# Filler products beside the late work of a recurrence, a first product on two row halves of TensorE, and the router's transpose ahead of the others

### Which function is being tuned?

```python
def _L0_ffn_ref(x, Wr, br, ln_g, ln_b, W1, b1, W2, b2):      # x: 1024 tokens of 64, 8 experts
    logits = xt @ Wr + br                                     # the router
    probs = softmax(logits); top_p, top_idx = top_k(probs, 2)
    weights = top_p / top_p.sum(-1)
    xn = (xt - mu) * rsqrt(var + 1e-5)
    xe = xn[None] * ln_g[:, None] + ln_b[:, None]
    h = gelu(einsum('end,edh->enh', xe, W1) + b1)             # first product, H = 256
    y = einsum('enh,ehd->end', h, W2) + b2                    # second product
    out = (weights * y[top_idx]).sum()

def _L1_conv_ref(x, w1, b1, w2, b2, w3, b3):                  # 3x3 taps on 16x16 images, in 4 groups of channels
    for i in range(4): A[..., 16*i:16*i+16] = conv1x1(A, w1) + b1
    A = relu(A)
    for i in range(4): A[..., 16*i:16*i+16] = conv3x3(A, w2) + b2
    A = relu(A)
    for i in range(64): A[..., i] = conv1x1(A, w3) + b3
    return A + x

def _L1_ffn_ref(...):                                         # 256 recurrent steps, batch 4
    for t in range(256):
        i, f, g, o = gates(x_t, h)                            # f is not used
        c = h * c + i * g
        h = o * tanh(c)

x = x + _L0_conv_ref(_ln_c(x), ...)                           # a memory trained over 16 steps
t = t + _L0_ffn_ref(_ln_t(t), ...)
x = x + _L1_conv_ref(_ln_c(x), ...)
t = t + _L1_ffn_ref(_ln_t(t), ...)
```

### Which lines change?

Four things change. Fillers now also follow the steps with late work, one to six of them, of 256 or 512 columns, and they write columns 64 to 127 of the array's output instead of 0 to 63. The late experts' work is regrouped: both first products of an expert in one step, the next expert's spread in the next, the second product in the third. The experts' first product has its two halves of 128 outputs on two row halves of the array, with weights and tokens laid out twice over the partitions, and its weights are loaded from memory in that layout (a further 512 KB). The router's input is transposed by itself, before the normalized tokens, which are now written twice side by side ahead of their transposes.

```diff
--- before.py
+++ after.py
@@ -40,7 +40,7 @@
 NORM3 = POST + 4
...
 
-AFTER = (8, 14, 10, 4, 0, 20, 4, 28)
+AFTER = (8, 8, 10, 3, 0, 20, 4, 28)
 L2B, L2A, L1B, L1A = range(4)
...
 SQ = float(np.sqrt(3.0 * RT2PI * KAPPA))
@@ -84,10 +84,10 @@
         gsel = sb("gsel", [3, 3, 128])
...
         br = sb("br", [128, E])
-        lng = sb("lng", [D, E])
+        lng = sb("lng", [128, E])
         lnb = sb("lnb", [D + 1, E])
         w1 = sb("w1", [D + 1, E, H])
-        w1g = sb("w1g", [128, E, H])
+        w1g = sb("w1g", [128, E, 128])
         b1p = sb("b1p", [128, E * HC])
...
         b2 = sb("b2", [E, D])
@@ -260,9 +260,9 @@
                                 (c1p[:, :, :], "c1p", "ld_c1"), (c1last[:, :], "c1last", "ld_c1"),
...
                                 (Ps[0], "memw", "ld_m"), (xs[:, :, :], "x", "ld_xs"),
-                                (lng[:, :], "lng", "ld_w1"), (lnb[:, :], "lnb", "ld_w1"), (w1[:, :, :], "w1", "ld_w1"),
+                                (lng[:, :], "lng", "ld_w1"), (lnb[:, :], "lnb", "ld_w1"), (w1[:, :, :], "w1", "ld_w1"), (w1g[:, :, :], "w1g", "ld_w1"),
                                 (w2[:, :, :, :], "w2", "ld_w2"), (b2[:, :], "b2", "ld_w2"),
-                                (wr[D:128, :], "wr", "ld_r"), (br[:, :], "br", "ld_r"), (notfirst[:, :], "notfirst", "ld_r"),
+                                (wr[0:D, :], "wr", "ld_r"), (br[:, :], "br", "ld_r"), (notfirst[:, :], "notfirst", "ld_r"),
                                 (w3[:, :], "w3", "ld_3"), (b3[:, :], "b3", "ld_3"), (cb2[:, :], "cb2", "ld_3"),
...
                                 (cw[:, :, :, :], "cw", "ld_cw")):
@@ -281,12 +281,11 @@
             nc.gpsimd.memset(pads[:, :, :], 0.0)
...
             for t in (*img, *zim):
-                nc.gpsimd.memset(t[:, :, :], 0.0)
-            nc.gpsimd.memset(x2A[:, :], 0.0)
-            nc.gpsimd.memset(w1g[:, :, :], 0.0).then_inc(sem("cleared"), 1)
+                ins = nc.gpsimd.memset(t[:, :, :], 0.0)
+            ins.then_inc(sem("cleared"), 1)
             pool.wait_ge(sem("cleared"), 1)
-            pool.wait_ge(sem("ld_w1"), 48)
-            nc.gpsimd.tensor_tensor(w1g[0:D, :, :], w1[0:D, :, :], wide(lng[:, :], H), ALU.mult).then_inc(sem("w1g"), 1)
+            pool.wait_ge(sem("ld_w1"), 64)
+            nc.gpsimd.tensor_tensor(w1g[:, :, :], w1g[:, :, :], wide(lng[:, :], 128), ALU.mult).then_inc(sem("w1g"), 1)
 
...
                 nc.gpsimd.tensor_tensor(ktokP[:, n, :, :], mid(KK[:, n, 0:D], B), wide(mb, D), ALU.mult).then_inc(sem("ktok"), 1)
@@ -554,23 +553,30 @@
                     ins.then_inc(sem("f_y"), 1)
...
 
-            pe.wait_ge(sem("ld_w1"), 48)
+            pe.wait_ge(sem("ld_w1"), 64)
             for k in range(E * HC):
...
             busy(AFTER[1], 7)
-
-
             pe.wait_ge(sem("XT"), 1)
             for n in range(NT):
+                ins = nc.tensor.transpose(bk[0:D, 6 + n // 4, (n % 4) * 128:(n % 4 + 1) * 128], xn[:, n, :], ident)
+                if n % 4 == 3:
+                    ins.then_inc(sem("XT_ps"), 1)
+            busy(AFTER[3], 1)
+
+            pe.wait_ge(sem("XT"), 2)
+            for n in range(NT):
+                if n == 4:
+                    pe.wait_ge(sem("XT"), 3)
                 ins = nc.tensor.transpose(bk[:, 2 + n // 4, (n % 4) * 128:(n % 4 + 1) * 128], XT[:, 2 * (n % 4) + n // 4, :], ident)
...
             for n in range(NT):
-                ins = nc.tensor.matmul(bk[:, 0, n * E:(n + 1) * E], t1T[64:128, place(n):place(n) + 128], wr[64:128, :],
+                ins = nc.tensor.matmul(bk[:, 0, n * E:(n + 1) * E], t1T[0:D, n * 128:(n + 1) * 128], wr[0:D, :],
                                        start=True, stop=True)
...
             pe.wait_ge(sem("x2A"), 2)
@@ -579,12 +585,12 @@
 
...
 
+                if g >= 2:
+                    pe.wait_ge(sem("hT"), g * HC - 2)
                 for c in range(HC):
-                    k = g * HC + c
-                    if k >= 4:
-                        pe.wait_ge(sem("hT"), k - 3)
-                    nc.tensor.matmul(bk[:, 4 + k % 4, 0:width(g)], w1g[:, g % E, c * 128:(c + 1) * 128],
-                                     x2A[:, tokens(g)], start=True, stop=True).then_inc(sem("hid_ps"), 1)
+                    r = slice(c * D, (c + 1) * D)
+                    nc.tensor.matmul(bk[:, 4 + (g * HC + c) % 4, 0:width(g)], w1g[r, g % E, :], x2A[r, tokens(g)],
+                                     start=True, stop=True).then_inc(sem("hid_ps"), 1)
 
...
 
@@ -701,20 +707,23 @@
                 return nc.tensor.matmul(bk[row:row + D, 2 * (s // CH % 2) + k, c:c + B], lvh[:, g, :], hist[:, s, :],
...
 
-            def late_expert(e, j):
-
-                if j < 2:
-                    if e == 0 and j == 0:
-                        pe.wait_ge(sem("t3T_far"), 1)
-                    else:
-                        pe.wait_ge(sem("hT"), (2 * E + e) * HC + j)
-                    nc.tensor.matmul(bk[:, 5, 0:256], w1g[:, e, j * 128:(j + 1) * 128], x2A[:, tokens(2 * E)], start=True,
+            def late_up(e):
+
+                if e == 0:
+                    pe.wait_ge(sem("t3T_far"), 1)
+                pe.wait_ge(sem("late_sp"), e + 1)
+                pe.wait_ge(sem("hT"), (2 * E + e) * HC)
+                for c in range(HC):
+                    r = slice(c * D, (c + 1) * D)
+                    nc.tensor.matmul(bk[:, 5 + c, 0:256], w1g[r, e, :], x2A[r, tokens(2 * E)], start=True,
                                      stop=True).then_inc(sem("hid_ps"), 1)
-                if j == 1:
-                    if e:
-                        pe.wait_ge(sem("late_sp"), e)
-                    nc.tensor.matmul(bk[:, 6, 0:256], sel[:, e * 128:(e + 1) * 128], W3[:, tokens(2 * E)], start=True,
-                                     stop=True).then_inc(sem("spread"), 1)
+
+            def late_spread(e):
+
+                if e:
+                    pe.wait_ge(sem("hT"), (2 * E + e) * HC - 1)
+                nc.tensor.matmul(bk[:, 5 if e else 6, 0:256], sel[:, e * 128:(e + 1) * 128], W3[:, tokens(2 * E)], start=True,
+                                 stop=True).then_inc(sem("spread"), 1)
 
...
 
@@ -760,12 +769,16 @@
             def late(s):
...
                 m = s - LATE
-                if 0 <= m < 3 * E and m % 3 < 2:
-                    late_expert(m // 3, m % 3)
+                if s == 0:
+                    late_spread(0)
+                elif m < 3 * E and m % 3 == 0:
+                    late_up(m // 3)
+                elif m < 3 * E - 3 and m % 3 == 1:
+                    late_spread(m // 3 + 1)
                 elif 5 <= m < 3 * E + 3 and m % 3 == 2:
...
                 elif s == BACK:
-                    pe.wait_ge(sem("late_yT"), 1)
+                    pe.wait_ge(sem("late_sp"), E + 1)
                     for q in range(B):
...
                                                start=True, stop=True)
@@ -798,9 +811,19 @@
                     for q in range(B):
...
                     ins.then_inc(sem("t3T_ps"), 1)
-                else:
-                    return False
-                return True
+
+            def filling(s):
+
+                m = s - LATE
+                if m < 0 or s > CONV + 33:
+                    return FILL, FILL_N
+                if m < 3 * E:
+                    return (3, 5, 2 if m >= 5 else 6)[m % 3], 256
+                if s < BACK:
+                    return 1 if m % 3 == 2 else FILL, FILL_N
+                if s < CONV:
+                    return 2 if s in (BACK, NORM2 + 13, NORM2 + 15) else FILL, FILL_N
+                return FILL if s - CONV in (20, 26, 32) else 1, FILL_N
 
...
                 inputs_part(0, g)
@@ -810,9 +833,8 @@
                 recurrent(s, 0)
...
                 recurrent(s, 2).then_inc(sem("gate_o"), 1)
-                fills = FILL
-                if late(s) or LATE <= s <= BACK or CONV <= s < CONV + 34:
-                    fills = 0
+                late(s)
+                fills, n = filling(s)
                 if s % CH == 2 and s // CH == 3:
...
                 if s % CH == 2 and s // CH == 7:
@@ -821,7 +843,7 @@
                     inputs_part(s // CH + 1, s % CH // 4)
...
                 for _ in range(fills if s + 1 < S else 0):
-                    nc.tensor.matmul(bk[0:D, 7, 0:FILL_N], idle[:, 0:D], idle[:, 128:128 + FILL_N], start=True, stop=True)
+                    nc.tensor.matmul(bk[64:128, 1, 0:n], idle[:, 0:D], idle[:, 128:128 + n], start=True, stop=True)
 
...
             for n in range(NT):
@@ -927,12 +949,14 @@
             act.wait_ge(sem("b1_ps"), 1)
...
             root(3)
+            for n in range(2):
+                act.wait_ge(sem("XT_ps"), n + 1)
+                nc.scalar.copy(t1T[0:D, n * 512:(n + 1) * 512], bk[0:D, 6 + n, :]).then_inc(sem("t1T"), 1)
             table(ACT.Gelu)
...
 
-            act.wait_ge(sem("XT_ps"), 2)
-            nc.scalar.copy(t1T[64:128, 512:1024], bk[64:128, 3, :]).then_inc(sem("t1T"), 1)
```

(35 more changed lines are left out.)

### What does the profiler show before the change?

One profiled execution on the slowest core, in us unless ns is written; L12 is line 12 of the kernel. 1 busy time (PEld: TensorE's weight loads), 2 busy tenths in 40 slices (PEclk: granted clock), 3 DMA queues, 4 the chain that ended last, 5 costly groups with the idle time before them and its releaser, 6 DMA issues.

```text
span 580.7 us, 10949 instructions
## 1 busy us (share of the span) xinstructions
PE 536.3 (92%) x3837; PEld 338.9 (58%) x3837; DVE 293.2 (50%) x1366; ACT 232.7 (40%) x1124; POOL 114.4 (20%) x111
## 2 busy tenths in 40 slices
PE   7899999999999999989988999988999999999996
PEld 3688888888574446745654788744444444444443
DVE  3866666666656663343446333365444444444443
ACT  2355555555336431054533333434333333333332
POOL 7287777777210000002200000000000000000000
PEclk9799999999989999985559555599999999999998
DMA  7500000000000000000000000000000000000000
GB/s 213 215 0 2 2 1 1 1 1 2 1 1 1 2 0 1 1 0 2 1 1 2 1 2 1 1 1 2 1 1 2 2 1 1 2 1 2 2 1 19
DMA packets 2872, 7.13 MB, mean 12 GB/s; under 512 B 1404, under 2 KB 1985, under 8 KB 2625
## 3 DMA queue, kind: packets, MB, share of 16 engines
q1 hardware_dynamic: 2818, 6.44, 3.3%
HBM read 6.18 MB, written 0.26 MB: 11 GB/s over the span
## 4 chain that ended last, share of the span: by engine, by line
PE 62%; DVE 18%; ACT 13%; issue 6%; DMA 0%; DVEq 0%; ACTq 0%
PE bk L701 14%; PE bk L660 8%; DVE bk L1471 7%; ACT gi L1038 6%; DVE mem L1474 5%; ACT bk L1042 5%; PE bk L348 4%; PE bk L586 3%; PE bk L711 2%; PE bk L516 2%; PE bk L604 2%; PE bk L497 2%; PE bk L475 2%; PE bk L485 2%; PE bk L400 1%
## 5 line engine op out<-in xcount | busy, mean ns | idle before, releaser
L701 PEld LDWEIGHTS bk<-mem,lvh 65*64 65x64 f32 x1536 | 94.2, 156 | 134.3 <-DVE mem L1474 124.6
L824 PE MATMUL bk<-idle 128*64 128x512 bf16 x534 | 150.7, 389 | 0.0
L701 PE MATMUL bk<-mem,lvh 65*64 65x4 f32 x1536 | 116.7, 218 | 25.4 <-DVE mem L1474 10.6
L1471 DVE TENSOR_TENSOR_SCAN bk<-gi 64x12 f32<-64x12 f32 x256 | 52.0, 203 | 120.9 <-ACT gi L1038 118.2
L1038 ACT ACTIVATE gi<-bk 128x4 f32<-128x4 f32 x256 | 45.0, 176 | 152.1 <-PE bk L701 151.4
L1474 DVE SCALAR_TENSOR_TENSOR mem<-og,bk 64x4 f32<-64x4 f32 x256 | 38.5, 150 | 53.7 <-ACT bk L1042 53.7
L824 PEld LDWEIGHTS bk<-idle 128*64 128x64 bf16 x534 | 45.8, 113 | 17.4 <-issue 1.5
L1042 ACT ACTIVATE bk<-bk 64x4 f32<-64x4 f32 x256 | 36.6, 143 | 42.6 <-DVE bk L1471 38.7
L1478 DVE SCALAR_TENSOR_TENSOR gi<-mem,bk 64x4 f32<-64x4 f32 x255 | 39.1, 153 | 8.8
L1040 ACT ACTIVATE og<-bk 64x4 f32<-64x4 f32 x256 | 42.8, 167 | 1.2
L1128 DVE TENSOR_TENSOR mem<-mem,bk 128x256 f32<-128x256 f32 x64 | 27.0, 422 | 17.1 <-PE bk L393 11.4
(11 more groups left out here) (320 smaller groups left out, 801.6 us busy)
## 6 DMA issues: line engine op xcount, KB each, us to landing
cw<-in_cw SPq DMA_DIRECT2D x1, 3456.0 KB, 11.3
w<-in_w SPq DMA_DIRECT2D x1, 520.0 KB
mem<-in_memw SPq DMA_DIRECT2D x1, 512.0 KB, 3.7
w<-in_w SPq DMA_DIRECT2D x1, 512.0 KB
xm<-in_xm SPq DMA_DIRECT2D x1, 256.0 KB, 2.6
xs<-in_x SPq DMA_DIRECT2D x1, 256.0 KB, 4.2
out<-xs SPq DMA_DIRECT2D x1, 256.0 KB, 2.0
consts<-in_consts SPq DMA_DIRECT2D x1, 134.0 KB, 2.5
```

What stands on the lines that cost most here:

```text
L701: return nc.tensor.matmul(bk[row:row + D, 2 * (s // CH % 2) + k, c:c + B], lvh[:, g, :], hist[:, s, :], start=False, stop=True, skip_group ...
L824: nc.tensor.matmul(bk[0:D, 7, 0:FILL_N], idle[:, 0:D], idle[:, 128:128 + FILL_N], start=True, stop=True)
L1471: nc.vector.tensor_tensor_scan(c_t.rearrange("p b k -> p (b k)"), gi[0:D, 0:3 * B], gi[D:2 * D, 2:2 + 3 * B], 0.0, ALU.mult, ALU.add).then ...
```

### What were the times without the change?

| | |
|---|---|
| time, median of 2 runs | 584.58 us (583.94 to 585.22) |
| time of the profiled execution | 582.77 us |
| its span | 580.7 us |
| mean granted TensorE clock | 0.894 |
| PE busy | 536.3 us (92%) |
| DVE busy | 293.2 us (50%) |
| ACT busy | 232.7 us (40%) |

### What did the forecast say?

TensorE, at its 1.2 GHz level, was taken to bound both late stretches. The terms, 584.6 - 13 - 11 + 2 - 6 - 1 + 1, were given as about 552.6; predicted 553 us, 8 in 10 between 545 and 567.

### What happened to the run time?

Faster: a run takes 5.0% less time than it did.

The changed kernel takes 553.55 us (median of 11 runs, 552.35 to 555.67), the kernel before in the same comparison 583.41 us (median of 10 runs). The ratio is 0.950, with a 95% interval of 0.947 to 0.953. The profiled execution took 552.35 us and its span is 550.6 us, 30.1 less than before.

What follows compares the result with a forecast made beforehand.

Steps and rivals of the forecast that it cites:

- Its main mechanism: Late experts' and late convolution's stretches: fillers there hold the clock at 2.4 GHz for most of both, instead of 1.2.
- The late convolution: Recurrent steps beside the convolution: 36 steps of 1.15 to 1.25 us take about 43 us, 13 saved.
- The late experts: Recurrent steps beside the late experts: 28 steps at 1.25 us each take about 35 us, 11 saved.
- a clock that might still fall at the start: Late experts' stretch: 2 us taken off the saving for the first microseconds, where the clock may still fall.
- TensorE's crowding: Late experts' steps: halved first product, its Gelu and the fillers crowd them more, so 1.25 us each.
- The experts' main stage: TensorE is the chain there too; overlapping row halves of the first product save about 6 us.
- 6 plus 1: Experts' main stage: about 6 us saved by row halves, about 1 by the earlier router.
- 0.35 saved for 256 tokens: Main stage, first product of a half-width expert: about 0.35 us saved each if row halves overlap.
- about 6 of the 8 experts: Main stage: ScalarE's Gelus pace the beginning, so only about 6 of the 8 are counted; 6 us in the sum.
- The earlier router: Router ahead of the experts' main stage: about 1 us saved, an estimate.
- 0 to 1 us of loss: Extra weight load and wider copies: they take back about 0 to 1 us; the sum adds 1.
- 9 us net expected from the late experts: Late experts' stretch: 11 us saved, less 2 for a clock that may fall in its first microseconds.

### Why was the prediction right in its total, and where its terms were off?

The forecast was 553 us and 553.55 was measured. Its main mechanism is shown, but the closeness of the number is luck. The terms of the sum were added up wrongly: 584.6 - 13 - 11 + 2 - 6 - 1 + 1 is 556.6 us, not the 552.6 that the forecast was rounded from. And several terms were off, with misses that partly cancelled.

**Main cause: the clock.** The prediction said that TensorE ran at half speed just where no filler stood beside the late work, and that fillers there would hold the upper level. With the fillers taken out of the changed kernel again, the granted clock in the late convolution fell from 1.00 to 0.50, its 34 steps went from 38.8 back to 52.4 us, and the kernel took 576.2 us. With only the fillers added to the kernel before, those steps took 38.8 us and the recurrence 303.4 us instead of 324.0: 20.6 us, about two thirds of the 30.1 by which the profiled spans differ. Before the change, a busy TensorE (51.98 of the 54.00 us from 320 to 374 us, in the late convolution) did not keep the clock up; a busy share at the low level is made of the same products at greater length (1.15 us for four of them, 0.64 at the upper level). The Trainium skill, "TensorE: Matmul & The Clock Gate", Part 1, describes a clock gate with these two levels, released by recent activity of the engine. The traces agree on the levels: each stretch of the clock is at 0.50 or at 1.00. Fillers beside the late work don't hold the upper level in every execution: in a second trace of the same changed kernel the clock was at 0.50 from 266.7 to 273.5 us, beside the late experts, whose 24 steps took 35.9 us instead of 34.8.

**The late convolution: right.** It was put at 13 us saved, with steps of 1.15 to 1.25 us. It gave 13.8, and its steps of 1.14 us are as long as the plain ones. The parts of a step were put too low: four products take 0.64 us (at most 0.56 was expected), a filler 0.33 (0.22 was). With 0.17 of gate products they add up to the 1.14, just as long as the recurrence's own round through ScalarE and VectorE, so the late work costs these steps nothing. The norm steps between the two stretches gave 1.3 us that the sum had no term for.

**The late experts: the term that was mis-sized.** It had 11 us saved at 1.25 us a step, less 2 for a clock that might still fall at the start. In the profiled execution the clock didn't fall, and still only 6.6 us came from steps 0 to 30. Steps 1 to 25 took 34.8 us, 1.45 each, because every third step took 1.95. I blamed TensorE's crowding beforehand; it was VectorE. Its small scan, which every step waits for, took 1.00 us instead of 0.19 whenever GpSimd multiplied a late expert's hidden units (1.27 us). With GpSimd's product cut to 16 columns (the late tokens' expert weights left out) the scan took 0.19, the 24 steps 28.7 us, 1.19 each, and the kernel 548.0 us. In the kernel before, too, the scan took over 0.8 us beside most of these products, and the chain of waits runs through it in some steps (start us, us, what):

```profile
272.81 0.84 DVE bk L1471
```

But there TensorE's own late product beside it, 1.22 us long, ended at 273.91 us, and the gate products that waited for the scan's result began at 274.05. By these two times, an estimate, a short scan would have saved only about 0.1 us of that step, which took 1.9: the slower product had hidden the wait. The Trainium skill, "SBUF — State Buffer", in its section "Who interferes with whom", says that a VectorE instruction with two SBUF inputs contends with a GpSimd instruction that reads SBUF, and calls the port pair that they share an exclusive lock. The rows agree: the scan has two SBUF inputs, and it ended 0.05 us after GpSimd's product.

**The experts' main stage: right in kind, 3.8 us instead of 6 plus 1.** Row halves do overlap: a first product went from 1.72 to 1.06 us for 512 tokens and from 0.86 to 0.63 for 256. With both halves on the same 64 rows it took 1.91 and 1.06 us, and the stage 61.8 us instead of 56.3. I took 0.35 saved for 256 tokens; it was 0.23, since halving the time of the columns (0.86 to 0.43) came with a fixed 0.20 us. I also counted about 6 of the 8 experts, because ScalarE's Gelus would pace the first ones. In the kernel before they didn't: ScalarE was idle for 0.17 us before most of these Gelus, until TensorE's product ended. The first six full-width products gained almost nothing for another reason. The first three ended 2 us before the router's token weights were ready, so TensorE stood idle for 2.00 us where it had been idle for 0.22. Right behind that the clock was at 0.50 for 3.4 us, and the transposes of the weights took 1.51 us instead of 1.04 and the fourth expert's product 2.06 us, against 1.06 at the full clock; then two Gelus, 1.25 us together, stood on the chain. From the start of these transposes to the first spread it took 5.9 us, before 6.0. What is left is 2 full products at 0.66 and 8 half-width ones at 0.23: 3.2 us, and the stage behind its first spread shrank by 3.0 (36.5 to 33.5). The earlier router gave 0.7 (from the biases' products to the transposes of the weights 17.5 us before, 16.8 after), where 1 was estimated. The 56.3 us are those of an execution with short falls of the clock: with the clock at 0.50 for 10.2 us at the beginning of the stage instead of 3.4, two other traces with the same main stage have 59.1.

**The opening: not forecast.** The sum allowed 0 to 1 us of loss for the additional load and the wider copies; the pair of traces shows 4.3 us gained before the memory layer's last products. It isn't a fixed gain of the change: with the same opening these products began at 150.0, 151.6, 154.0 and 154.2 us in four traces, and at 154.3 and 152.0 with the old one. The time that the clock spends at 0.50 in the opening goes with it. In the three traces of the kernel before and of the changed opening in which it was at 0.50 for 10.2 us, from about 21 us on, the products began at 154.0, 154.2 (changed opening) and 154.3 (old opening); where it was low for 3.4 us once or twice between 8 and 29 us, at 150.0, 151.6 (changed) and 152.0 (old). So traces of like clock differ by at most 0.4 us between the openings. Whether GpSimd's shorter opening adds a microsecond or two stays open in the measured times: lengthening it again gave 556.1 against 554.2 us, with overlapping intervals.

So 9 us net expected from the late experts were 6.6, and 7 less 0 to 1 from the main stage were 3.8; 13.8 instead of 13, 1.3 from the norm steps and the lucky 4.3 of the opening made up for it. The terms together had 28.0 us saved and the two traces 30.1; the slip of 4.0 us in the addition, and a start from 584.6 us where the kernel before later had a median of 583.4, brought the forecast to the measured time.

### What carries over to other kernels?

Look at the granted clock stretch by stretch before looking at the busy share: where real work at the low level fills the engine, adding idle products to it can shorten it, and an experiment that takes them out again shows the worth in one run. When a stretch gets faster, the wait that was hidden beneath it sets its new length; search the trace before for instructions that last much longer than their twins, since here scans of 0.8 us among 0.19 us ones stood there to be seen. Count the saving of a faster product only for those iterations in which its engine is the one waited for, and look at what the engine does with the time: here the first three products ended 2 us early, TensorE stood idle, and the clock fell just behind. And add up the sum a second time: a slip can make a forecast look better than its terms.

### What did the runs show of the hardware?

- A fixed 0.2 us for products on 64 rows between products of another form: the four instructions of a first product took 1.72 us (512 tokens) and 0.86 (256) on 128 rows, and 1.91 and 1.06 with the same columns on 64 rows and no overlap. On two row halves they took 1.06 and 0.63, half the columns' time (0.86 and 0.43) and again 0.20. It comes once per group of such products: twelve in a row took 5.34 us on 64 rows and 5.15 on 128. Over the ten groups behind the first spread it makes 2.0 us, and the stage behind its first spread took 38.6 us with both halves on the same 64 rows, against 36.5 on 128 rows. The Trainium skill, "TensorEngine Tiling (Array Packing)", section Tiling Modes, says that a change of the tiling mode drains the array; these rows agree in sign, but no run here shows that the drain is what the 0.2 us are.
- If the 0.20 us are fixed, two row halves gave the full factor of two on the rest, on instructions in the order half 1, half 1, half 2, half 2.
- The clock fell where the faster products left TensorE idle: in all five traces with the row halves in the main stage it was idle for 2.00 us before the transposes of the token weights, and the clock was at 0.50 for 3.4 us from 0.4 to 1.5 us after their start. In the three traces without the row halves there, one of them the changed kernel with both halves on the same rows, it was idle for 0.22 us and the clock stayed at 1.00.
- The same program's clock in the first 34 us differs from run to run: 1.00 from 26 to 30 us in one trace of the unaltered changed kernel and 0.50 in the other, whose memory layer reached its last products 4.2 us later.
